# Third convolutions of both units on 64-row tiles, with unit 1's levels copied as unit 0's are, and two orders changed in the spatial gate

## The diff under test

A second copy buffer holds the levels of unit 1: four copies are issued by SyncE and four by GpSimd once all levels of that unit are in `qa`, and TensorE waits for all eight ahead of that unit's third convolution. Both third convolutions use 64-row products, the nine taps of banks 0 and 1 first, then those of banks 2 and 3. VectorE multiplies all four gates of a unit and then adds x twice, where it did one addition between the third and the fourth gate. The spatial convolution of unit 1 goes ahead of tap 4's products rather than behind them, and the spread of its gates one tap sooner too.

```diff
-        pairs = sb("pairs", [P, 2, 2, PIX], F16)
+        pairs = sb("pairs", [P, UNITS, 2, 2, PIX], F16)
...
         def complete(kind, u, i):
-
-            return Q * stage(kind, u) + ((0, 2, 1, 3)[i] if (kind, u) == (2, 0) else i) + 1
+            return Q * stage(kind, u) + i + 1
...
                     for term in range(2):
-                        sp.dma_start(pairs[quad(2 * pair + term), i, :, :], qa[quad(2 * pair + i), 0:2, :]).then_inc(pairs_in, 16)
+                        sp.dma_start(pairs[quad(2 * pair + term), 0, i, :, :], qa[quad(2 * i + pair), 0:2, :]).then_inc(pairs_in, 16)
+
+            sp.wait_ge(q_pool, 2)
+            sp.wait_ge(q_act, 2)
+            sp.wait_ge(q_dve, 4)
+            for i in range(2):
+                for term in range(2):
+                    sp.dma_start(pairs[quad(term), 1, i, :, :], qa[quad(2 * i), 2:4, :]).then_inc(pairs_sp, 16)
...
             second_input(1, 0)
+            pool.wait_ge(q_pool, 2)
+            pool.wait_ge(q_act, 2)
+            pool.wait_ge(q_dve, 4)
+            for i in range(2):
+                for term in range(2):
+                    pool.dma_start(pairs[quad(2 + term), 1, i, :, :], qa[quad(2 * i + 1), 2:4, :]).then_inc(pairs_pool, 16)
...
                     apply_gate(u, r)
                     if (u, r) == (0, 2):
                         chan_gate(1)
+                for r in range(Q):
                     if not y_by_pool(r):
                         add_x(u, r)
...
+            def pair_taps(u, taps, i):
+
+                if u == 0 and i == 0:
+                    pe.wait_ge(pairs_in, 16 * 2 * Q)
+                if u == 1 and i == 0:
+                    pe.wait_ge(pairs_sp, 16 * Q)
+                    pe.wait_ge(pairs_pool, 16 * Q)
+                for n in taps:
+                    for col in range(Q):
+                        for pair in range(2):
+                            mm = pair_product(u, BY_COLUMN[n], col, pair, i, n == 0, n == TAPS - 1)
+                            if n == TAPS - 1 and col == Q - 1:
+                                mm.then_inc(conv_mm, 1)
...
-                if n == 4:
+                if n == 3:
                     spatial_conv(1)
-                if n == 7:
+                if n == 6:
                     for r in range(Q):
                         spread_gates(1, r)
             pe.wait_ge(*emptied(1, 0, 0))
             keep_warm(5, early)
             for n in range(TAPS):
                 tap_products(1, 1, n)
-            for n in range(TAPS):
-                tap_products(2, 0, n)
-
-            for n in range(TAPS - 4):
-                tap_products(2, 1, n)
-            for rows in ((0, 1), (2, 3)):
-                for n in range(TAPS - 4, TAPS):
-                    tap_products(2, 1, n, rows)
+            third_ready(0)
+            for i in range(2):
+                pair_taps(0, range(TAPS), i)
+            third_ready(1)
+            for i in range(2):
+                pair_taps(1, range(TAPS), i)
```

More of the change, by code:

```diff
@@ L183, in build @@
         inv_ok, inv_mm, w1_ok, w2_ok, w2_int_ok = sem("inv_ok"), sem("inv_mm"), sem("w1_ok"), sem("w2_ok"), sem("w2_int_ok")
-        band_ok, pairs_in = sem("band_ok"), sem("pairs_in")
+        band_ok = sem("band_ok")
+        pairs_in, pairs_sp, pairs_pool = sem("pairs_in"), sem("pairs_sp"), sem("pairs_pool")
         q_pool, q_act, q_dve, ratio_ok, total_ok, res_ok = sem("q_pool"), sem("q_act"), sem("q_dve"), sem("ratio_ok"), sem("total_ok"), sem("res_ok")
@@ L802, in third_product, with pair_product @@
                                         src[:, rows + top:rows + low, left + b - 1:right + b - 1], start=start, stop=stop)
-            def pair_product(tap, col, pair, i, start, stop):
+            def pair_product(u, tap, col, pair, i, start, stop):
                 h, s = divmod(col, 2)
@@ L811, in pair_product, with third_ready @@
                 both = slice(2 * C * pair, 2 * C * (pair + 1))
-                src = pairs[both, i, s, :].rearrange("p (y x) -> p y x", x=W)
+                src = pairs[both, u, i, s, :].rearrange("p (y x) -> p y x", x=W)
                 rows = ROWS * h + a - 1
-                dst = bank(2, 0, 2 * pair + i)[quad(col), :].rearrange("p (y x) -> p y x", x=W)[:, top:low, left:right]
+                dst = bank(2, u, 2 * i + pair)[quad(col), :].rearrange("p (y x) -> p y x", x=W)[:, top:low, left:right]
                 return nc.tensor.matmul(dst, w2_pair[both, C * (3 * a + b):C * (3 * a + b + 1)],
                                         src[:, rows + top:rows + low, left + b - 1:right + b - 1], start=start, stop=stop)
+            def pair_taps(u, taps, i):
[10 more added lines that the diff above has]
+                                mm.then_inc(conv_mm, 1)
+            def third_ready(u):
+                pe.wait_ge(w2_ok, Q)
+                pe.wait_ge(q_pool, u + 1)
+                pe.wait_ge(q_act, u + 1)
+                pe.wait_ge(q_dve, 2 * (u + 1))
+                for i in range(Q):
+                    pe.wait_ge(*emptied(*EMPTIED_FIRST[2, u], i))
             def tap_products(kind, u, n, rows=range(Q)):
@@ L833, in tap_products @@
                 if n == 0 and kind == 2:
[L834 to L840, removed]
+                    third_ready(u)
+                elif n == 0 and (kind, u) in EMPTIED_FIRST:
                     for i in range(Q):
                         pe.wait_ge(*emptied(*EMPTIED_FIRST[kind, u], i))
[L843 to L850, removed]
                 terms = 2 if kind == 2 else 1
```

## The program it belongs to

```python
# layer 0: weights mixed per image, then a channel gate and a spatial gate
out = conv(x, w_of_image)                         # first convolution
out = out * cw[:, :, None, None]                  # channel gate
sp = concatenate([mean(out, axis=1), max(out, axis=1)])
sw = sigmoid(bn(conv7x7(sp, sa_w)))               # spatial gate
x = out * sw + x                                  # called y in the kernel
# layer 1: integer weights and 8-bit activation levels
out = pact(bn(conv3x3(x, wquant(w1))), a1)        # second convolution
out = pact(bn(conv3x3(out, wquant(w2))), a2)      # third convolution
y = requant(out, s3) + requant(x, s3)
return pact(y, a3)
```

## Where the time went without the edit

| | before |
|---|---|
| time, median of 3 | 100.98 us (100.93 to 101.29) |
| profiled execution, its own time | 101.39 us |
| span of its profile | 98.6 us |
| granted TensorE clock, mean | 0.966 |
| PE busy | 82.3 us (83%) |
| DVE busy | 57.3 us (58%) |
| ACT busy | 38.7 us (39%) |
| POOL busy | 27.9 us (28%) |
| copies `pairs<-qa`, from issue to landing | 2.6 us median, 594 ns per issue on SyncE |

### Its profile

How to read it: one execution, slowest core, us unless ns; L and a number is a source line. 1 busy time by engine, 2 the same in 40 slices (tenths; PEclk the granted TensorE clock), 3 DMA queues, 4 the chain that set the end, 5 groups by cost and what they waited for, 6 DMA issues and landing times.

```text
span 98.6 us, 3990 instructions
## 1 busy us (share of the span) xinstructions
PE 82.3 (83%) x1777; PEld 46.9 (48%) x1777; DVE 57.3 (58%) x145; ACT 38.7 (39%) x92; POOL 27.9 (28%) x54
## 2 busy tenths in 40 slices
PE   5999999899989999999789999959999797465000
PEld 1344339367725453757345564714687456342000
DVE  2166564889253979129997703599100809969910
ACT  3345210794055800177781016257000805482800
POOL 1062300100000383002737000299600200683650
PEclk9999999999999999999999999999999999999655
DMA  1998221433033322330000000000296000275292
GB/s 54 360 414 353 97 97 42 153 113 101 12 113 110 106 60 58 108 106 0 0 7 0 7 0 7 0 0 0 60 216 163 7 0 7 63 205 165 61 267 101
DMA packets 4544, 9.35 MB, mean 95 GB/s; under 512 B 912, under 2 KB 1680, under 8 KB 4528
## 3 DMA queue, kind: packets, MB, share of 16 engines
q1 hardware_dynamic: 3696, 7.87, 24.5%
q0 software_dynamic: 448, 0.92, 3.5%
q10 hardware_dynamic: 384, 0.33, 1.2%
HBM read 5.96 MB, written 2.10 MB: 82 GB/s over the span
## 4 chain that ended last, share of the span: by engine, by line
PE 77%; ACT 7%; issue 6%; DVE 4%; POOL 3%
PE conv_ps L777 20%; PE conv_ps L925 13%; PE conv_ps L789 10%; PE trio_ps L789 8%; PE trio_ps L890 4%; PE conv_ps L815 4%; PE trio_ps L801 4%; PE misc_ps L903 3%; POOL out L366 3%; PE trio_ps L756 3%; PE misc_ps L801 2%; ACT levels L447 2%; PE trio_ps L919 2%; DVE conv L609 1%; ACT conv L399 1%
## 5 line engine op out<-in xcount | busy, mean ns | idle before, releaser
L777 PE MATMUL conv_ps<-xa,mixed 32*32 32x496 f32 (+3 forms) x576 | 19.6, 581 | 0.4 <-ACT mixed L395 0.4
L925 PE MATMUL conv_ps<-idle 128*128 128x512 f16 x60 | 17.3, 433 | 2.2 <-DVE idle L513 1.2
L777 PEld LDWEIGHTS conv_ps<-xa,mixed 32*32 32x32 f32 x576 | 10.0, 104 | 6.7 <-issue 3.2
L925 PEld LDWEIGHTS conv_ps<-idle 128*128 128x128 f16 x60 | 6.0, 109 | 10.1 <-issue 3.5
L622 DVE TENSOR_REDUCE stats<-trio_ps 128x16 f32<-128x512 f32 x16 | 9.9, 684 | 1.3 <-PE trio_ps L890 1.3
L341 POOL TENSOR_TENSOR y<-conv,xb 128x512 f32<-128x512 f32 x4 | 5.5, 1386 | 18.3 <-DVE conv L636 18.3
L789 PE MATMUL conv_ps<-y,w_int 32*32 32x496 f32 (+3 forms) x288 | 10.1, 581 | 0.3 <-issue 0.3
L366 POOL DMA_DIRECT2D out<-conv x14 | 7.4, 535 | 9.4 <-ACT conv L452 9.4
L789 PE MATMUL trio_ps<-y,w_int 32*32 32x496 f32 (+3 forms) x216 | 9.6, 580 | 0.0
L789 PE MATMUL misc_ps<-y,w_int 32*32 32x496 f32 (+3 forms) x72 | 9.5, 580 | 0.0
L801 PE MATMUL misc_ps<-qa,w_mat 32*32 32x496 f16 (+3 forms) x72 | 5.0, 373 | 3.2 <-issue 3.2
(11 more groups left out here) (126 smaller groups left out, 123.1 us busy)
## 6 DMA issues: line engine op xcount, KB each, us to landing
xa<-in_x SPq DMA_DIRECT2D x4, 512.0 KB, 5.4
xb<-in_x SPq DMA_DIRECT2D x8, 256.0 KB, 3.1
pairs<-qa SPq DMA_DIRECT2D x8, 128.0 KB, 2.6
out<-conv SPq DMA_DIRECT2D x16, 64.0 KB, 2.3
out<-conv POOLq DMA_DIRECT2D x14, 64.0 KB, 2.4
ex<-in_experts SPq DMA_DIRECT2D x1, 576.0 KB, 7.5
band<-in_band_rows SPq DMA_DIRECT2D x1, 384.0 KB, 2.9
w_raw<-in_w_rows SPq DMA_DIRECT2D x2, 144.0 KB
```

What stands on the lines that cost most here:

```text
L777: return nc.tensor.matmul(dst, mixed[quad(row), u, a, b, s::2], src[:, rows + top:rows + low, left + b - 1:right + b - 1], start=start, st ...
L925: nc.tensor.matmul(ps, idle[:, 0:P], idle[:, :], start=True, stop=True)
```

## Forecast, written ahead of the run

TensorE was taken as the bound: 5.1 us less matmul, a 2.2 us wait added, products ending 2.9 us sooner. Gain 2.5 us with the clock kept, about 1 us with it partly lost; predicted 98.9 us, range 97.9 to 101.2.

## On the chip

Slower: a run takes 1.0% more time than it did.

| | before | after |
|---|---|---|
| time, median of 10 runs | 100.94 us | 102.06 us |
| span of the profiled execution | 98.6 us | 99.9 us |
| its own time | 101.39 us | 101.75 us |
| PE busy | 82.3 us | 81.5 us |

The change makes the kernel slower: the ratio of the times is 1.0103, 95% interval 1.0061 to 1.0146. The forecast was 98.9 us. A ratio is taken over undisturbed runs alone, against runs of the kernel before made beside them, so it can differ a little from the quotient of two medians.

What follows compares the result with a forecast made beforehand.

Steps and rivals of the forecast that it cites:

- Four copies on each queue land by about 83.5 us: Ahead of unit 1's third convolution: copies issued from 79.08 us, 0.59 us an issue and 2.6 us to landing.
- TensorE stands some 2.2 us: Between the third convolutions: TensorE, done with unit 0 at 81.4 us, waits some 2.2 us for unit 1's copies.
- Its products then run for 4.0 us: Unit 1's third convolution on 64-row tiles: products run from 83.6 to 87.6 us, 2.9 us sooner than before.
- The doubt: TensorE's clock may drop in the 2.2 us stand; falling partway through unit 1's products, it takes half the gain.
- All of the 5.1 us of matmul lies on the path: Unit 1's third convolution, 9.1 us, becomes like unit 0's 4.00 us; the 5.1 us removed lies on the path.
- The tail follows nearly whole: VectorE's results for unit 1 at the kernel's end: finish near 91.5 us, 2.5 us sooner, output copies shifting too.
- The earlier gates bring little: Unit 1's second convolution stays behind idle products ending at 67.33 us, though y would be there 0.8 us sooner.
- The strongest way to a slower kernel: Clock falls to 0.50 in the stand and stays; unit 1's products take 8 us, end at 91.6; kernel 101.9 us.

## Looking back

### Why the prediction was wrong

**Main cause.** The change is slower because TensorE waits for unit 1's copied levels to land. It stands 4.5 us, from about 81.5 to 86.0 us, and its clock then runs at half speed for 3.4 us of the 5.8 us in which it does unit 1's third convolution. With that wait alone taken away, the copies still being made but the products reading unit 0's levels, the kernel took 97.27 us, 0.960 of the time before; with it, 102.06 us, 1.010 of the time before. So the wait and its clock cost 5.0%, where the wide tiles with nothing to wait for gave 4.0%.

**"Four copies on each queue land by about 83.5 us."** This step failed. It added one issue after the other and the 2.6 us that one copy took when SyncE sent them 0.59 us apart. Two queues at once offer the DMA engines about twice that, and one queue had already come near to filling them: while unit 0's eight copies ran in the kernel before, from 70.6 to 75.6 us, the busy share was 0.84 at 193 GB/s, and 1.00 at 221 GB/s in the fullest us (columns: stretch and length, busy time of PE, PEld, DVE, ACT and POOL, granted clock, DMA share, GB/s).

```profile
71.60:72.60 1.00, 1.00 (x45) 0.77 (x40) 0.00 (x0) 0.00 (x0) 0.00 (x0) 1.00 1.00 221
```

The eight copies are 1.05 MB, and at 221 GB/s that is 4.75 us from about 80.0 us, when the bytes begin to move, so 84.8 us and then the landing. It came at 85.75 us, with a median of 3.7 and 3.9 us to landing on the two queues. With the output copies held back until the level copies had landed, these landed at 85.68 us, so the output copies were no part of it. The second queue bought little: eight copies took 6.9 us from the first issue to the last landing on two queues, and unit 0's eight had taken 7.3 us on one.

With half the bytes in the same eight copies the last landed at 83.3 us, where the forecast had it. The rest of the forecast then came out nearly as it stood: TensorE did unit 1's products from 83.6 to 87.8 us (forecast 83.6 to 87.6) with the clock at 1.00 and VectorE ended at 92.2 us (forecast 91.5), both in the trace of the fastest of four runs, and the kernel took 99.02 us, 0.976 of the time before (forecast 98.9 us, 0.979). That the time fits so well is in part luck: VectorE's end 0.7 us late was made up by the 0.7 us outside the span. But the landing is the step that turned the gain into a loss.

**The rate of the DMA engines.** The Trainium skill, "DMA: Bandwidth & Descriptors", in "Where 436 GB/s comes from", has a ceiling of 435 GB/s that is to bind copies within SBUF. This case disagrees, and the measurement decides: copies from SBUF to SBUF moved 221 GB/s in the us in which the engines were fully busy, and 208 GB/s at a share of 0.88 over five us in the run with the output copies held back, about half of the ceiling. A single us of that run showed 295 GB/s, so 221 is a mean to reckon with and no hard limit. By the page's ceiling, as an estimate, the bytes would have taken 2.4 us and the forecast landing would have stood.

**"TensorE stands some 2.2 us."** Mis-sized with the landing: it was 4.5 us. It stopped at about the expected moment, 81.5 us, so the 2.3 us more are the copies' alone.

**"Its products then run for 4.0 us."** They ran for 5.76 us. The doubt was named, as the clock falling partway through, and it was right in kind: 1.00 through the stand, 0.50 from 86.3 to 89.7 us. With 17 idle products in the stand the clock stayed at 1.00, and the kernel took 101.02 us, 0.996 of the time before, 1.4% less than the change. The 4.0 us were also a little short at full clock: the same 144 products took 4.2 us with half the bytes, 4.8 us behind the idle products and 5.3 us with the wait away, the last two with a stop that is told of below. The forecast weighed a fall of the clock against a shorter stand only, and left it half the gain; the longer stand and the fall together took all. Late landing 2.4 us and slow products 1.8 us add up to the 4.2 us by which unit 1 ended after the forecast 87.6 us.

**"All of the 5.1 us of matmul lies on the path."** Right that it lies there, too large in size. With the wait away TensorE's last product ended at 86.4 us in place of 90.5, 4.1 us sooner, as unit 1's products took 5.3 us and not 4.0. VectorE's results ran nearly back to back from 79.4 to 91.8 us and ended 2.2 us sooner, so about half was left behind there. The spans were 2.9 us shorter (95.5 for 98.4 at the median), and 0.7 us more came from outside the span; the time fell by 4.0% (3.0 to 4.9%). The forecast knew nothing of those 0.7 us.

**"The tail follows nearly whole."** Only in part. In the change VectorE's last operation on unit 1 came later when TensorE's last product did, 95.86 us at its end for 93.95 before, 0.7 us more than TensorE's own delay of 1.2 us. Before, the first two banks of unit 1 were taken at 87.80 us while the last came at 90.5; after, at 89.76 us and 91.75 us. VectorE needs 2.8 us for two banks, so a gap of 2.0 us between the halves leaves it behind. In the other direction, 4.1 us of TensorE's gave 2.2 us of VectorE's.

**"The earlier gates bring little."** Right. Unit 1's second convolution began 0.31 us sooner, and with unit 1's third convolution put back on narrow tiles the rest of the change gave a ratio of 1.0027 (0.9971 to 1.0082), nothing that can be told.

**The strongest way to a slower kernel** was named as the clock at half speed for all of unit 1's products, 101.9 us. The time came out so, but by another sum: more than half of TensorE's delay against the forecast, 2.4 of 4.2 us, was the late landing. Nowhere did the forecast ask what the DMA engines can carry.

### What to carry to other kernels

Before a copy is put ahead of TensorE, divide all bytes that must land together by the rate in a window where the DMA share is near 1; a per-copy latency read from spaced copies doesn't hold when twice as many are sent at once. Here 1.05 MB had to land within the 2.7 us left of unit 0's third convolution, from 78.8 to 81.5 us. Price a stand of TensorE together with the clock behind it: here 4.5 us of standing cost another 1.4 us, and idle products gave that back but not the stand. When a change halves an engine's instructions, look at what its stops were before pricing the busy time: of the 9.1 us to be cut here, 3.2 us were stops.

### What the runs showed of the hardware

Copies within SBUF moved 221 GB/s in the us in which the DMA engines' share was 1.00, and 208 GB/s at 0.88 over five us with nothing but these copies under way, while the page of before shows up to 414 GB/s in the slices where the inputs load. A second queue issued them faster and landed the last of eight 6.9 us behind the first issue, for 7.3 us on one queue.

The clock's fall doesn't come at a fixed time behind the last product. It came 1.4 us behind TensorE's last product in the kernel before, 1.7 us behind it, in the stand, with the outputs held, 2.6 us with the wait away, and only with the restart, 4.8 us behind, in the change. A stand of 1.6 us, with half the bytes, kept it at 1.00 in its trace.

The narrow tiles had stops that the forecast took as part of their price. The waits of TensorE from 77 to 92 us of the kernel before (columns: total us, times, longest):

```profile
PE misc_ps L801 <- issue: 3.2, 2, 2.0
PE conv_ps L815 <- issue: 0.6, 1, 0.6
```

Of the 9.1 us of unit 1's third convolution before, 3.2 us were two stops in which nothing that the profile shows held TensorE: 83.24 to 85.23 us and 87.99 to 89.23 us. With unit 1 put back on narrow tiles in the changed kernel there were 3.0 us of them again.

The traces point to where they come from. The stops fall behind the 1,612th and the 1,740th product of the kernel, 128 products or 256 instructions apart, as each product has its weight load. With the wait away and with the idle products the one stop fell behind the 1,612th product as well, though in the latter 17 idle products had been put ahead of it. And each of these six stops ended 1.2 to 1.4 us after a packet of 16 KB on the DMA queue that the profile names instruction: 64 bytes for each of 256 instructions, as an estimate. Before, the two packets started at 82.87 and 86.75 us (from 82.8 to 82.9 us, then from 86.7 to 86.8 us: queue, packets, MB, share of 16 engines):

```profile
q8 instruction: 1, 0.02, 58.2%
```

```profile
q8 instruction: 1, 0.02, 71.1%
```

They had landed by 83.80 and 87.89 us. So TensorE most likely ran out of instructions there; the times and places agree in all four traces, but no run changed the fetch, so the cause isn't shown. Where the packet came early enough there was no stop: in the change it ended at 88.66 us and the next product began at 90.87 us, with half the bytes at 85.83 and 86.95 us.
